# Four stage borders of a two-layer gated transformer kernel without GpSimd's count, on one Trainium2 core

**Profile.** The page is one execution under the profiler, slowest core; times in us unless marked ns, Lnnn a source line. Parts: engine busy times, 40 slices in busy tenths (PEclk is TensorE's granted clock), DMA queues, the critical chain, the costliest instruction groups (busy, mean ns, idle before and its releaser), DMA issues. The chain is left out here.

```text
span 2201.8 us, 36092 instructions
## 1 busy us (share of the span) xinstructions
PE 1711.8 (78%) x9338; PEld 1228.3 (56%) x9338; DVE 1316.8 (60%) x3675; ACT 706.4 (32%) x1956; POOL 1057.1 (48%) x1049
## 2 busy tenths in 40 slices
PE   1968689688828999999998666676206999999993
PEld 0436466454516777777775333333206998888872
DVE  5112124565614567777776688989713667777774
ACT  1421122222203333333332233323203555454441
POOL 5013000757762333343333017777774666666662
PEclk9989899798968999999999777677557999999996
DMA  6865763833345677877642217333664668888884
GB/s 194 304 163 173 239 168 101 300 123 111 110 153 205 239 257 260 291 267 280 230 159 104 87 48 261 131 128 124 230 248 143 199 192 282 284 274 277 284 276 177
DMA packets 243971, 444.65 MB, mean 202 GB/s; under 512 B 92432, under 2 KB 174480, under 8 KB 241040
## 3 DMA queue, kind: packets, MB, share of 16 engines
q1 hardware_dynamic: 168352, 237.46, 34.2%
q0 software_dynamic: 48624, 166.30, 20.6%
q10 hardware_dynamic: 26816, 38.80, 5.2%
HBM read 281.09 MB, written 237.60 MB: 236 GB/s over the span
## 5 line engine op out<-in xcount | busy, mean ns | idle before, releaser
L959 PE MATMUL ps<-w_all,h_xT 128*128 x2112 | 548.1, 383 | 0.0
L976 PE MATMUL ps<-w_all,h_hT 89*128 (+1 forms) x1472 | 416.4, 387 | 0.0
L706 POOL DMA_INDIRECT y_b<-h_y,h_ix x320 | 321.2, 1004 | 194.5 <-issue 123.3
L706 POOL DMA_INDIRECT y_a<-h_y,h_ix x208 | 208.0, 1000 | 345.9 <-DVE h_y L1720 334.7
L959 PEld LDWEIGHTS ps<-w_all,h_xT 128*128 128x128 f32 x2112 | 345.4, 192 | 46.2 <-issue 0.8
L689 POOL DMA_INDIRECT xs_b<-h_x,slot_of x256 | 267.2, 1044 | 169.6 <-DVE slot_of L1569 92.2
L952 PE MATMUL ps<-ident,h_x 128*128 128x128 f32 x1056 | 205.4, 275 | 113.8 <-DMA h_x<-xs_b 71.5
L1720 DVE TENSOR_SCALAR h_y<-ps,h_sum 128x256 f32<-128x256 f32 x528 | 253.9, 481 | 36.7 <-issue 26.1
L976 PEld LDWEIGHTS ps<-w_all,h_hT 89*128 89x128 f32 (+1 forms) x1472 | 239.6, 191 | 29.0 <-issue 0.4
L689 POOL DMA_INDIRECT xs_a<-h_x,slot_of x192 | 191.7, 999 | 118.3 <-issue 57.9
L952 PEld LDWEIGHTS ps<-ident,h_x 128*128 128x128 f32 x1056 | 148.4, 142 | 173.9 <-issue 112.2
(11 more groups left out here) (241 smaller groups left out, 2251.3 us busy)
## 6 DMA issues: line engine op xcount, KB each, us to landing
xs_b<-void_d SPq DMA_DIRECT2D x40, 1128.0 KB
h_x<-xs_b SPq DMA_DIRECT2D x80, 564.0 KB, 7.7
xs_a<-void_d POOLq DMA_DIRECT2D x26, 1128.0 KB, 5.8
h_x<-xs_a SPq DMA_DIRECT2D x52, 564.0 KB, 4.1
h_c<-y_a ACTq DMA_DIRECT2D x28, 768.0 KB, 5.9
w_all<-in_exp SPq DMA_DIRECT2D x6, 2560.0 KB, 23.0
h_x<-y_b SPq DMA_DIRECT2D x28, 512.0 KB
s_b<-y_b SPq DMA_DIRECT2D x28, 512.0 KB
```

What stands on the lines that cost most here:

```text
L706: pool.indirect_dma_start(y_d[L.name], bass.IndirectOffsetOnAxis(ap=h_ix[:, s:s + 1], axis=0), h_y[:, s % YB, :], None).then_inc(q["y_st"] ...
L959: m = pe.matmul(ps[:, 2 + s % 2, 0:2 * L.H], h_xT[:, s % 2, c, :], w_all[:, bass.ds(e * L.W + c * 2 * L.H, 2 * L.H)], start=(c == 0), stop ...
L976: m = pe.matmul(ps[:, 6 + s % 2, 0:D], h_hT[0:w, s % 2, j, :], w_all[0:w, bass.ds(e * L.W + L.up0 + j * D, D)], start=(j == 0), stop=(j == ...
```

**Starting point.**

| what | value |
|---|---|
| median of 3 runs | 2205.35 us (2201.47 to 2207.07) |
| the profiled execution's own time | 2203.81 us |
| its span, first to last instruction | 2201.8 us |
| busy: PE, DVE, POOL, ACT | 78%, 60%, 48%, 32% of the span |
| the four scatter phases on POOL | 192, 208, 256 and 320 indirect DMAs |

**Computes.**

```python
x = x + tanh(g_xattn[0]) * attention_over_heads(layernorm(x), ctx)          # layer 0
x = x + tanh(g_ffn[0])   * experts(layernorm(x), E=16, top=6, H=176)        # + a shared expert
x = x + tanh(g_xattn[1]) * wkv_recurrence(layernorm(x), ctx)                # layer 1
x = x + tanh(g_ffn[1])   * experts(layernorm(x), E=64, top=8, H=96)

def experts(x):                    # per row: softmax over E, the best `top` experts, their weights
    y = zeros_like(x)
    for e in range(E):
        y += weight[:, e] * (silu(x @ w1[e]) * (x @ w3[e])) @ w2[e]
    return y
```

**Modification.**

`end_stage` is split. A new `wait_stage` only waits, and the count that it waits for is a sum over stages: five engines count in A and B, four from G0 on. GpSimd no longer counts in G0, H0, M, H1 and I1. It goes from `dispatch` straight to `experts`, waits for the others at H0 (ahead of the columns of L725) and at I1, and has no drain at any of these borders. Two new helpers, `rows_landed` and `results_landed`, hold the waits for `row_st` and `y_st`. SP waits for the rows before it counts in G0 and M, and for the results before it loads `k_a` and before it loads `c_a`. ACT waits for the results of layer 0 before it overwrites `h_y` (under its other name `e_xT`), DVE before it clears layer 1's routing tiles, GpSimd itself for those of layer 1 at the end.

```diff
+        ended_by = {"A": 5, "B": 5, "G0": 4, "H0": 4, "M": 4, "H1": 4, "I1": 4}
+        def wait_stage(eng, name):
+            eng.wait_ge(stage_done, sum(ended_by[s] for s in stages[:stages.index(name) + 1]))
         def end_stage(eng, name):
-            n = stages.index(name) + 1
             eng.drain().then_inc(stage_done, 1)
-            eng.wait_ge(stage_done, 5 * n)
+            wait_stage(eng, name)
+        def rows_landed(eng, L):
+            for s in range(NB):
+                eng.wait_ge(lay[L.name]["row_st"][s], 16 * GT * L.K * (NG // NB))
+        def results_landed(eng, L):
+            for s in range(YB):
+                eng.wait_ge(lay[L.name]["y_st"][s], 16 * (L.tiles // YB))
...
+            rows_landed(sp, L0)
             end_stage(sp, "G0")
...
+            results_landed(sp, L0)
             sp.dma_start(k_a[:], y_of[NG - 1, :, :, 0:L0.K * D]).then_inc(k_in, 16)
...
+            rows_landed(sp, L1)
             end_stage(sp, "M")
...
             end_stage(sp, "H1")
+            results_landed(sp, L1)
             sp.wait_ge(s_done, NT - GT)
...
                 for b in range(0, L.tiles // TD):
                     body(b)
-                for s in range(YB):
-                    pool.wait_ge(q["y_st"][s], 16 * (L.tiles // YB))
...
             dispatch(L0)
-            dispatched(L0)
-            end_stage(pool, "G0")
             experts(L0)
-            end_stage(pool, "H0")
+            wait_stage(pool, "H0")
...
             dispatch(L1)
-            dispatched(L1)
-            end_stage(pool, "M")
             experts(L1)
-            end_stage(pool, "H1")
-            end_stage(pool, "I1")
+            results_landed(pool, L1)
+            wait_stage(pool, "I1")
...
+                    if g == 1:
+                        results_landed(act, L0)
...
+            results_landed(dve, L0)
```

More of the change, by code:

```diff
@@ L691, in dispatch @@
                                 h_x[:, g % NB, j, :], None).then_inc(q["row_st"][g % NB], 16)
-            def dispatched(L):
-                for s in range(NB):
-                    pool.wait_ge(lay[L.name]["row_st"][s], 16 * GT * L.K * (NG // NB))
             def experts(L):
```

**Forecast.** GpSimd's drains at four borders, 33.0 us with scattered rows already in DRAM, were taken as the bound. Terms -7.75 - 0.6 - 7.76 - 8.9 + 8.8 = -16.2 us, from 2205.35 to 2189.2 us; range 2177 to 2197.

**After the run.** The kernel now needs 0.8% less time.

| | before | after |
|---|---|---|
| median of the runs, 4 each | 2204.64 us (2201.47 to 2207.07) | 2186.82 us (2183.39 to 2190.61) |
| span of the profiled execution | 2201.8 us | 2184.8 us |
| ratio of the medians, 95% interval | | 0.992 [0.9899, 0.9941] |

The change makes the kernel 17.8 us faster by the medians (13 to 22 us by the interval), where 16.2 us were forecast.

What follows compares the result with a forecast made beforehand.

Steps and rivals of the forecast that it cites:

- G0, M and H1: Borders open earlier without GpSimd's drain: 7.75 us at G0, 7.76 at M, 8.9 at H1.
- H0: Border opens early, but the `wk_pad` drain then takes 8.4 us and holds ACT's scaling: only 0.6 us gained.
- The end: The block's closing drain takes 8.87 us, H1's drain, instead of 46 ns: 8.8 us lost.
- The first rival: GpSimd settles its bill while resting: closing drain costs nothing, `wk_pad` still pays; -25.0 us, 2180.4; chance 0.10.
- the second: Cost belongs to drains directly following waits for scatters; H0 gains 7.1, end loses nothing: -31.5 us, 2173.8; chance 0.06.
- The third: Bill keeps growing: 16.4 us at `wk_pad`, 23.6 at the closing drain; +6.5 us, 2211.9, at 41.0 ns apiece; chance 0.11.
- the bill stops growing: A GpSimd drain's cost levels off at 7.9 to 8.9 us, some 95 to 107 DMAs open at once.
- The two moved drains: About 8.4 us at `wk_pad` where 0.26 us stood, about 8.9 us at the block's end where 46 ns stood.
- the other reading: From GpSimd's early drains: each pays about 0.085 us per DMA issued since the drain before, whenever it comes.

Runs made afterwards that it cites:

- c1: The kernel before, with GpSimd raising the count at G0, H0, M and H1 by a semaphore instruction instead of a drain: 2173.65 us, 0.9873.
- a2: The changed kernel, but GpSimd waits, drains and counts at G0 and M as before the change: 2204.45 us, 1.0002 against the kernel before.
- b1: The changed kernel with further GpSimd drains 32 scatters ahead of the end of H0 and 16 ahead of H1's: 2171.27 us, 0.9878.
- d1: The changed kernel with further GpSimd drains 96 scatters ahead of the end of H0 and 100 ahead of H1's: 2186.56 us, one run.
- d2: The changed kernel with further GpSimd drains 104 scatters ahead of the end of H0 and 112 ahead of H1's: 2187.14 us, one run.
- a4: The changed kernel plus a GpSimd drain before its I1 wait; DVE sets the edge columns, the `wk_pad` drain goes: 2167.6 us, 0.9843 against the kernel before.
- a1: The changed kernel, but GpSimd waits, drains and counts at H0, H1 and I1 as before the change: 2187.26 us, 0.9932 against the kernel before.
- b2: The changed kernel with further GpSimd drains 128 scatters ahead of the end of H0 and 64 ahead of H1's: 2172.18 us, one run.

**Why the prediction was right.**

**What bounds it.** The reading that the drains of GpSimd, with the rows landed, are the time at the borders was right, and c1 shows it alone: the drains at the borders away and nothing else changed, 28 us gained (23 to 33 by the interval).

**G0, M and H1** came within 0.1 us each of their terms. At H1 the 8.85 us are real at the border and then lost: a2, which has only H0 and H1, is level with the kernel before.

**H0.** The border opened early, ACT had its table and DVE its mean, and the `wk_pad` drain held both, as the step said: 0.59 us gained where 0.6 were expected. Of its 8.79 us, 0.45 belong to the columns and the empty drain (the intercept of b1, d1 and d2), and 8.34 to 102 scatters at 81.7 ns.

**The end.** 8.87 us were predicted and measured. The first rival (a bill that settles in a rest) asked for a short closing drain and fell by it; the second (nothing is owed) fell at `wk_pad`. The third, a bill of 16 us or more, fell at both, and a4 puts a number on it: 976 scatters, 8.86 us.

**The step that was wrong though its numbers came out** is "the bill stops growing". From 41.0, 40.2, 30.8 and 27.7 ns a scatter the prediction read one ceiling of some 95 to 107 DMAs. There is none: at `wk_pad` 128 scatters cost 2.25 us and 104 cost 8.94. The bill grows by 81.7 ns a scatter and falls by 106 scatters at each pause behind the 113th. The two moved drains cost what the drains at H0 and H1 had because the same 208 and 320 result scatters stand ahead of them and leave 102 and 108 again, and the row scatters further back add nothing to them (a1, a4). That both sizes come near 9 us is luck of this kernel's counts: with 128 scatters behind it the `wk_pad` drain is a quarter of the forecast, as in b2. What held is the other reading, taken from 1, 8 and 18 plain DMAs: about 0.085 us for each, whenever the drain comes. It is 0.0817 for a scatter.

**The landing and the postamble.** From the last scatter's end to SP's first load there are 1.85 us at G0, and a drain 20 us after that still takes 8.87 us. The Trainium skill (DMA: Bandwidth & Descriptors, Anatomy of one DMA — SWDGE (gpsimd) path) gives a GpSimd DMA a fixed cost of about 2 us and puts most of it into the memory's receipt ahead of the semaphore. The 1.85 us are of that size, what they consist of no run shows, and the drain is a cost beside them. The closing drain took 46 ns behind one that had paid and 8869 ns where none had. The Trainium skill (VectorE: DVE Perf Modes, The DRAIN you can't avoid) has about 12 ns, constant, for the runtime's own drains in a preamble and postamble. The prediction's first rival read the block's closing drain as one of them; it does not behave so here, and the measurement decides.

**Open.** The row scatters do not fit the same count. At G0 192 of them, at M 256, cost 7.88 and 7.89 us, which is 96 open on the line above; with 106 at a time it would be 86 and 44, if a row scatter costs what a result scatter does. How their 96 and 160 were taken off was not tried, nor why they add nothing to the bills at H0's border and the end, nor what lengthens the inserted drains. Nor is the 1.0 us between the ledger and the spans explained, beyond that the stages between vary by as much.

**What to carry to other kernels.**

Here a drain of GpSimd behind a run of its own DMAs cost time that no semaphore of those DMAs shows, so where other engines need the data, let them wait for the DMAs' semaphores, or let GpSimd raise the count by a semaphore instruction without a drain. Taking such a drain away pays only if no other drain on the path comes due: look for the next one on that queue, the program's last included, and put one where GpSimd idles beside others' work. When a cost is read from few sizes, vary the size before calling a plateau: here two of the four rows that looked like a ceiling are points of a saw-tooth, and the other two are still open.

**What was not expected of the hardware.**

- A GpSimd drain behind result scatters that have landed costs 81.7 ns for each of them up to 112 (16 to 112, seven points on two lines), regardless of age: 8.874 us right behind the landing, 8.869 us some 20 us later.
- GpSimd pauses behind the 113th result scatter since its stage's start or since a drain, and again 106 further on, for 2.8 to 4.4 us, and a later drain has 106 scatters fewer to pay for each such pause (128, 160, 200, 208, and twice 106 at 320). So at `wk_pad` 128 scatters cost 2.2 us (0.45 of it columns and the empty drain) and 104 cost 8.9.
- An SP drain that follows its own waits took 7 ns, against 0.13 us before.
